# A two-block transformer kernel on eight cores: scales turned later in the narrow tiles, half 0's inverse turned later, the last stage put in another order

## The chip, the cores and the metric

The kernel runs on the 8 cores of one Trainium2 chip, as one program per core, without traffic between the cores. Each core has TensorE (PE, with its weight loads PEld), VectorE (DVE), ScalarE (ACT), GpSimd (POOL) and SyncE (SP), which only issues DMAs here. The time is that of the slowest core in device microseconds; the kernel before has a median of 335.83 us over three runs (335.63 to 336.03).

## The reference, cut to what matters

Tokens are 4 x 1024 x 128. Two blocks follow each other; each adds an attention and a feed-forward to x, both fed with the layer norm of x.

```
xn = layernorm(x); t = rmsnorm(xn) * rms_w                       # block 0
q, k, v = t @ wq, t @ wk, t @ wv                                 # 8 heads of 64
out = softmax(q k^T / 8, causal) v * sigmoid(t @ w_gates)
x  += out @ wo + sigmoid(xr @ W_r^T) * (relu(xk @ W_k^T)^2 @ W_v^T)
xn = layernorm(x)                                                # block 1
q, k, v = silu(causal depthwise conv of 4 taps of xn @ W_in)     # 4 heads of 32; q, k normalised
alpha, beta, og = sigmoids of xn @ W_ctrl + b_ctrl
for each token:                                                  # state 32 x 32 per head
    state = alpha * (state - beta * (state k) k^T) + beta * v k^T
    read  = rmsnorm(state q);  attn = og * (read @ W_out + b_out) * ramp
x += attn + gelu(xn @ bin(w1)^T + b1) @ bin(w2)^T + b2           # weights binarised by rows
```

## The kernel before, in words

A core handles 8 tiles of 128 tokens of one batch entry (one core of a pair holds masked padding in front) and stores the last four tiles. Each engine has its own program, with all order written out by hand; they meet only through semaphores, and each engine takes its instructions strictly in its own order.

**Block 0** is a loop over slots p = 0 to 33 (L1621 on TensorE, L1016 on ScalarE, L2213 on VectorE). A slot p below 32 is one pair of heads of one tile, four slots a tile. Tiles 0 to 3 (p below NARROW = 16) are the narrow ones, with at most 512 keys and double-buffered scores. For a pair TensorE makes the scores (L1541), VectorE the negated maxima (L2198), ScalarE exp with its sum (L1000), TensorE turns the weights (L1527), VectorE and ScalarE copy the turned weights of one head each (L2065, L991), and TensorE multiplies by the values (L1565) into bank 5. In a tile's first following slot (`last_of`), VectorE makes the scale of each row, gate over sum, spread to 128 x 512 as gsb (L2179); TensorE turns it (L1580), ScalarE copies it to Rn (L1009), VectorE multiplies bank 5 by it (L2190). One slot later (`out_of`) TensorE multiplies by wo (L1594) and VectorE adds to X (L2172). Between these, `extras(2p)` and `extras(2p+1)` run small pieces of other work by slot number k: the block-0 feed-forward (QUAD, L413), the projections of the second half (k = 25, 27, 29, 31), the turn of the binarised weights (33, 35), and block 1 for the first half of the tokens, half 0 (FRONT, L421; SOLVE_ROWS, L426). GpSimd's program lies in one line from L479 to L686: feed-forward shifts, binarisation of w1 and w2 (L519 to L529), the product of the convolution's taps with W_in (L534), clearing of buffers, then the gates and decays of block 1.

**Block 1** is a chunked form of the recurrence. A half is 4 tiles x 4 heads = 16 units of 128 tokens, in blocks of 32. kk products (L1280) times decays give Lc; VectorE inverts the unit lower triangles of order 16 by 15 dependent rows (L2085), `solve_turn` (L2102) turns the result into Tc and Zc, `solve_spread` (L2112) places Tc in the wide Tx. Two triangles are merged to one of 32 by `b_y` = Bx Z, `b_zy` = Tx Y (L1314, L1321) and VectorE's `b_join` (L1956), which rewrites Tx. `b_w` (L1329) applies the inverse to values and keys; `b_ab` (L1356) and `b_maps` (L1983, L891) give for every block of 32 a map Ax and an addend Bc, and `b_state` (L1372 on TensorE, L2005 on VectorE) runs the chain state = Ax state + Bc, 16 steps a half, TensorE and VectorE in turn. For half 1 `b_pw` (L1337, P times W), `b_mo` and `b_ms` (L1382) give the reads, in three parts (READS, L429), which VectorE normalises (`b_read` and the rest) and `b_turn_out`, `b_out` finish. Half 1's own front (l_conv, f_control, f_tokens, f_gam, f_keys, f_kk, f_decay) and its feed-forward (f_hidden, b_ffn_out) run in `after_attention` (L939 ScalarE, L1441 TensorE; VectorE from L2229), beside the chain of half 0. St, Tx and other wide buffers lie in memory that block 0 used; GpSimd clears them and counts in back_zero.

Of the kernel before, what the change touches and what calls it, by code (L numbers as in the profile page):

```python
# [13 lines left out]
P = 128  # L14
# [8 lines left out]
def build(nc, A, out):  # L23
# [28 lines left out]
    with ExitStack() as ctx:  # L52
# [15 lines left out]
        for family, steps in {  # L68
            "conv": [f"conv1_{k}" for k in (2, 1, 0)] + [f"conv{i}_done" for i in (1, 2, 0)],
            "conv_v": [f"conv2_{x}{k}" for k in (2, 1, 0) for x in ("m", "")],  # L70
            "join": ["T_ready", "Z_ready", "Tx_ready"]
# [18 lines left out]
            "Y_ready": [f"Y{c}_ready" for c in "ab"],  # L90
# [322 lines left out]
        QUAD = {"k0": 1, "relu0": 2, "er0": 3, "xn1": 4, "turn1": 5, "turned1": 6, "v2_0": 8, "fo0": 9, "eg1": 10, "values1": 12,  # L413
# [63 lines left out]
        def _(g):  # L477
# [54 lines left out]
            g.wait_ge(S("taps_loaded"), 16)  # L532
            g.wait_ge(S("sign_ready"), 3)
            g.tensor_tensor(taps[:, :, :, :], taps[:, :, :, :],  # L534
                            w_in[:, :].rearrange("p (i d) -> p i d", i=3).unsqueeze(2).to_broadcast([P, 3, 4, D]), ALU.mult).then_inc(S("bin_step"), 1)
# [131 lines left out]
            clear(Px, 4)  # L667
            front_conv(0)
# [13 lines left out]
            g.wait_ge(S("Dt_ready"), count("Dt_ready", 1))  # L682
# [6 lines left out]
        def _(act):  # L689
# [183 lines left out]

            def b_join(s):
# [64 lines left out]
            def after_attention():  # L939
                b_join(0)  # L940
                first_root(rstd[:, CH:], ve[:, CH:], rms2[:, CH:], 4)
# [8 lines left out]
                b_first(1)  # L950
                f_sigmoids(1, 6, 3)
                f_decay(1, 1)
# [3 lines left out]
                f_sigmoids(1, 9, 3)  # L956
                l_squares(0)
                b_join(1)
# [76 lines left out]
        def _(pe):  # L1035
# [222 lines left out]
            def b_ffn_out(s, g):  # L1258
                wait(s, "h3_ready")
# [20 lines left out]
            def f_kk(s, heads, x=0):  # L1280
# [4 lines left out]
                elif x:  # L1285
                    wait_small(s, "qT_ready", "acc_ready")
# [1085 lines left out]
```

## Time and profile before

| | us |
|---|---|
| median of 3 runs | 335.83 |
| the profiled execution | 335.85 |
| its span (slowest core, 0) | 334.1 |
| spans of the eight cores | 330.2 to 334.1 |
| PE busy | 270.1 (81%) |
| DVE busy | 207.4 (62%) |
| ACT busy | 135.3 (40%) |
| POOL busy | 68.3 (20%) |

The chain of work that ended last is 60% TensorE, 22% VectorE, 9% ScalarE and 5% issue. Busy time of TensorE is modelled and does not mean that it runs at its peak. A wait is shown at the instruction that waited and names what released it; "issue" is time in which nothing that the profile shows was waited for.

### The profile page before, as it was taken

The page shows a single profiled execution, that of the slowest core. Times are in us where ns is not written, and L with a number is a line of the kernel's source. Part 1 is how long each engine was busy: PE and PEld are TensorE (multiplying, and loading weights), DVE is VectorE, ACT ScalarE, POOL GpSimd, SP SyncE. Part 2 cuts the span into 40 slices and gives each one's busy share as a digit, 9 for nine tenths or more (in the row PEclk, how much of TensorE's full clock was granted, in tenths as well). Part 3 has the DMA queues.
Part 4 walks back from the last instruction along what each step waited for, and adds up shares of the span by engine and source line. Part 5 has one row for each costly group of instructions (what it writes and reads, how often), then busy time and mean ns, then how long its engine had stood idle before and what let it go on. Part 6 is the DMA issues. An engine that isn't in the chain of part 4 may idle for free.

```text
span 334.1 us, 6607 instructions; the slowest of 8 cores (330.2 to 334.1 us)
## 1 busy us (share of the span) xinstructions
PE 270.1 (81%) x2597; PEld 189.8 (57%) x2597; DVE 207.4 (62%) x478; ACT 135.3 (40%) x315; POOL 68.3 (20%) x70
## 2 busy tenths in 40 slices
PE   0398779979589889999899999976975897598873
PEld 0244465446355566577567766666763365597761
DVE  2625544673735367497955589996674688673455
ACT  1223431524333546649544544472153338025101
POOL 2200120000980100093503000040042107510000
PEclk9999975969859999999999999997998599799855
DMA  4880000000000000000000000000000000000001
GB/s 117 186 194 1 2 1 0 2 0 0 2 0 0 2 0 4 0 2 2 0 2 3 3 2 1 2 0 2 0 0 4 2 1 0 2 0 4 2 2 32
DMA packets 9566, 4.84 MB, mean 14 GB/s; under 512 B 5184, under 2 KB 9152, under 8 KB 9536
## 3 DMA queue, kind: packets, MB, share of 16 engines
q1 hardware_dynamic: 9536, 4.42, 5.6%
q8 instruction: 21, 0.34, 0.5%
q14 instruction: 9, 0.07, 0.1%
HBM read 4.15 MB, written 0.26 MB: 13 GB/s over the span
## 4 chain that ended last, share of the span: by engine, by line
PE 60%; DVE 22%; ACT 9%; issue 5%; DMA 2%; POOL 1%; SPq 0%; ACTq 0%; DVEq 0%
PE ps_all L1554 8%; PE ps_all L1574 8%; PE ps_all L1537 7%; PE ps_all L1305 6%; PE ps_all L1139 5%; PE ps_all L1192 4%; PE ps_all L1605 3%; DVE nb L2203 3%; PE ps_all L1379 2%; ACT Pbuf L1005 2%; ACT PT L996 2%; DVE terms L2088 2%; DVE gsb L2186 2%; PE ps_all L1091 2%; DMA X<-in_L_attn_tokens_dram 2%
## 5 line engine op out<-in xcount | busy, mean ns | idle before, releaser
L2203 DVE TENSOR_REDUCE nb<-ps_all 128x1 f32<-128x128 f32 (+7 forms) x64 | 45.4, 751 | 21.2 <-PE ps_all L1561 21.0
L1574 PE MATMUL ps_all<-PT,V 128*64 128x128 f32 x576 | 40.4, 286 | 10.2 <-ACT PT L996 9.9
L1537 PE MATMUL ps_all<-ident,Pbuf 128*128 128x128 f32 x288 | 46.7, 291 | 2.2 <-ACT Pbuf L1005 1.4
L2070 DVE COPY PT<-ps_all 128x384 f32<-128x384 f32 (+3 forms) x48 | 25.3, 554 | 36.4 <-PE ps_all L1537 36.2
L1005 ACT ACTIVATE Pbuf<-ps_all,nb 128x128 f32<-128x128 f32 (+7 forms) x64 | 46.9, 743 | 1.8 <-DVE nb L2203 1.7
L996 ACT ACTIVATE PT<-ps_all 128x384 f32<-128x384 f32 (+3 forms) x48 | 21.9, 488 | 59.3 <-PE ps_all L1537 59.2
L1574 PEld LDWEIGHTS ps_all<-PT,V 128*64 128x64 f32 x576 | 32.5, 141 | 18.1 <-issue 17.3
L1554 PE MATMUL ps_all<-K,Qp 64*128 64x512 f32 (+3 forms) x192 | 41.4, 537 | 0.1
L1537 PEld LDWEIGHTS ps_all<-ident,Pbuf 128*128 128x128 f32 x288 | 32.6, 146 | 9.3 <-issue 5.0
L1554 PEld LDWEIGHTS ps_all<-K,Qp 64*128 64x128 f32 x192 | 16.5, 193 | 15.4 <-issue 14.4
L1379 PEld LDWEIGHTS ps_all<-St,Qp 128*128 128x128 f32 x62 | 13.0, 244 | 11.5 <-DVE St L2009 7.8
L1192 PE MATMUL ps_all<-x1T_last,taps 128*128 128x512 f32 x24 | 15.3, 748 | 1.6 <-DVE Lc L1945 0.9
L1379 PE MATMUL ps_all<-St,Qp 128*128 128x32 f32 x62 | 13.5, 304 | 2.3 <-DVE St L2009 2.3
L2088 DVE TENSOR_TENSOR terms<-Tt,Lt 128x2 f32<-128x2 f32 (+14 forms) x30 | 14.7, 491 | 0.4
L510 POOL TENSOR_TENSOR ce<-cy 128x512 f32<-128x512 f32 x2 | 2.1, 1039 | 57.0 <-ACT cy L716 57.0
L2009 DVE TENSOR_TENSOR St<-ps_all,Bc 128x32 f32<-128x32 f32 x31 | 5.9, 190 | 12.5 <-PE ps_all L1379 11.8
L1013 ACT ACTIVATE Rn<-ps_all 128x512 f32<-128x512 f32 x8 | 4.8, 598 | 21.4 <-PE ps_all L1589 21.3
L1005 ACT ACTIVATION_READ_ACCUMULATOR Pbuf<-ps_all,nb 128x1 f32 x64 | 13.3, 208 | 0.0
L2062 DVE COPY K<-ps_all 128x512 f32<-128x512 f32 x8 | 5.5, 692 | 12.2 <-PE ps_all L1139 12.2
L1561 PEld LDWEIGHTS ps_all<-causal,identb 128*128 128x128 bf16 x64 | 3.7, 98 | 15.8 <-issue 15.3
L781 ACT ACTIVATE ce<-ce 128x512 f32<-128x512 f32 x15 | 9.5, 631 | 7.8 <-DVE ce L1868 7.4
L1605 PE MATMUL ps_all<-wo_sb,xT_OT 128*128 128x128 f32 x64 | 11.1, 331 | 0.7 <-DVE eg L1725 0.7
(260 smaller groups left out, 476.5 us busy)
## 6 DMA issues: line engine op xcount, KB each, us to landing
taps<-taps_dram SPq DMA_DIRECT2D x1, 768.0 KB, 5.6
X<-in_L_attn_tokens_dram SPq DMA_DIRECT2D x2, 256.0 KB, 4.2
hT<-in_L_ffn_w_dram SPq DMA_DIRECT2D x2, 256.0 KB, 6.1
kqT<-in_L_attn_wv_dram SPq DMA_DIRECT2D x1, 256.0 KB, 4.3
wq_sb<-in_L_attn_wq_dram SPq DMA_DIRECT2D x1, 256.0 KB, 5.1
wk_sb<-in_L_attn_wk_dram SPq DMA_DIRECT2D x1, 256.0 KB, 6.4
wo_sb<-in_L_attn_wo_dram SPq DMA_DIRECT2D x1, 256.0 KB, 6.9
Tt<-unit_dram SPq DMA_DIRECT2D x1, 256.0 KB, 5.6
```

Source lines behind the costliest of these rows:

```text
L996: act.activation(turned_weights(p, 1)[:, first * P:last * P], turn_bank(part)[:, 0:(last - first) * P], ACT.Copy).then_inc(S("PTb_copied"), 1)
L1005: act.activation(weights_of(p, hh)[:, 0:W], heads_banks(p, hh)[:, 0:W], ACT.Exp, bias=nb[:, u:u + 1], accum_out=rs[:, u:u + 1]).then_inc(S ...
L1192: ins = pe.matmul(bank(qkv_bank(1, i)), taps[:, i, k, :], x1T_last[:, k:k + CH * P], start=(k == 0), stop=(k == 3))
L1305: return pe.matmul(bank(at)[:, c:c + m], lhs[:, i, :], flat[:, i * n:i * n + m], start=True, stop=True)
L1379: pe.matmul(state_bank(s), Ax[:, n % NB, n // NB, :], St[:, state_before(s, n), :], start=True, stop=True).then_inc(S(f"AS{n}_done"), 1)
L1537: ins = pe.transpose(turn_bank(part)[:, (j - first) * P:(j - first + 1) * P], weights_of(p, hh)[:, j * P:(j + 1) * P], ident[:, :])
L1554: pe.matmul(heads_banks(p, hh)[:, c * 512:c * 512 + w], Qp[r, tile, pair, :], K[r, pair, c * 512:c * 512 + w], start=True, stop=False)
L1574: ins = pe.matmul(bank(5)[64 * hh:64 * hh + 64, pair * P:(pair + 1) * P], V[:, j, (2 * pair + hh) * E:(2 * pair + hh + 1) * E], turned_wei ...
L1605: ins = pe.matmul(out_bank(tile)[:, 0:P], OT[:, pair * P:(pair + 1) * P], wo_sb[:, pair, :], start=(pair == 0), stop=(pair == PAIRS - 1))
L2070: v.tensor_copy(turned_weights(p, 0)[:, first * P:last * P], turn_bank(part)[:, 0:(last - first) * P]).then_inc(S("PTa_copied"), 1)
L2088: v.tensor_tensor(part, Tt[:, 0:i, :, 0:i].rearrange("p c b j -> p b c j"), Lt[:, 0:i, :, i].rearrange("p j b -> p b j").unsqueeze(2).to_b ...
L2203: v.tensor_reduce(nb[:, u:u + 1], heads_banks(p, hh)[:, 0:W], AX.X, ALU.max, negate=True).then_inc(S("max_ready"), 1)
```

## The change

- In the narrow tiles TensorE turns the scales behind the product of the last pair with the values (and ahead of the next turn of weights), and ScalarE copies them behind the two exps of the slot. The mixed output and gates of the block-0 feed-forward go from k = 8 to k = 9 on TensorE.
- GpSimd waits with the binarisation until the scales of tile 2 are made (gs_ready 3). The product of the taps goes from there to behind the first clearing. St is cleared as soon as all weights are turned, and the last diagonal waits for Z_ready in place of Dt_ready.
- Half 0: `solve_turn(0)` goes from k = 64 to k = 65, behind the last tile's scaled rows; both halves' spread of Tc to Tx goes from VectorE to ScalarE (`b_inverse`). `b_y(0, (0,))` goes behind the last attention_out.
- After the attention all three programs are in another order. On TensorE: kk of half 1 ahead of `b_ab(0)`; state steps of half 0 between single taps and hidden products; both merges of half 1 between states 8 and 15; the feed-forward output behind the second `b_w` (it waits for Pc_ready); P times W two units a step in half 1's chain; reads and outputs at its end. VectorE and ScalarE follow.

```diff
@@ GpSimd
             g.wait_ge(S("alpha_ready"), 2)
+            g.wait_ge(S("gs_ready"), 3)
...
-            g.wait_ge(S("taps_loaded"), 16)
-            g.wait_ge(S("sign_ready"), 3)
-            g.tensor_tensor(taps[:, :, :, :], taps[:, :, :, :], ...
...
             clear(Px, 4)
+            g.wait_ge(S("taps_loaded"), 16)
+            g.tensor_tensor(taps[:, :, :, :], taps[:, :, :, :], ...
...
-            g.wait_ge(S("x1_done"), TILES)
+            g.wait_ge(S("PT_turned"), turned_before(NP))
+            g.memset(St[:, :, :], 0.0).then_inc(S("back_zero"), 1)
             g.wait_ge(S("conv1_done"), count("conv1_done", 1))
-            g.memset(St[:, :, :], 0.0).then_inc(S("back_zero"), 1)
...
-            g.wait_ge(S("Dt_ready"), count("Dt_ready", 1))
+            g.wait_ge(S("Z_ready"), count("Z_ready", 1))
@@ ScalarE
+            def b_inverse(s):
+                act.wait_ge(S("back_zero"), 3)
+                spread(s, Tx[:, :, :], Tc[:, :, :], "Tx_ready", "T_ready")
...
+                if k == 65:
+                    b_inverse(0)
...
-                b_join(0)
                 first_root(rstd[:, CH:], ve[:, CH:], rms2[:, CH:], 4)
+                b_join(0)
...
+                f_decay(1, 1)
                 f_sigmoids(1, 6, 3)
-                f_decay(1, 1)
...
+                b_inverse(1)
+                b_join(1)
                 l_squares(0)
-                b_join(1)
...
-                if last_of(p) is not None and p < NP:
+                if last_of(p) is not None and NARROW < p < NP:
                     copy_scales(last_of(p))
...
                     exponentials(p, 1)
+                if last_of(p) is not None and p <= NARROW:
+                    copy_scales(last_of(p))
@@ TensorE
             def b_ffn_out(s, g):
-                wait(s, "h3_ready")
+                wait(1, "Pc_ready")
...
-                    wait_small(s, "qT_ready", "acc_ready")
+                    wait_small(s, "qT_ready", "h3_ready")
@@ TensorE, after_attention, as it is now
+                b_y(0, (1,)); f_xn(1); b_zy(0, (0,)); l_conv(1); f_control(1); b_zy(0, (1,)); f_tokens(1, (1,))
+                b_w(0, 0); f_gam(1); f_keys(1, (1,)); f_kk(1, range(H1)); l_conv(2, (0, 1)); b_ab(0, 0)
+                l_conv(2, (2, 3)); f_decay(1); b_state(0, 0); l_conv(0, (0,)); b_state(0, 1); l_conv(0, (1,))
+                b_state(0, 2); l_conv(0, (2,)); b_state(0, 3); f_tokens(1, (2,)); l_conv(0, (3,)); b_state(0, 4)
+                f_hidden(1, 0); b_state(0, 5); f_hidden(1, 1); b_state(0, 6); f_hidden(1, 2); b_state(0, 7)
+                f_hidden(1, 3); b_state(0, 8); b_y(1, (0,)); b_state(0, 9); b_y(1, (1,)); b_state(0, 10)
+                f_tokens(1, (0,)); b_state(0, 11); b_zy(1, (0,)); b_state(0, 12); b_state(0, 13); b_zy(1, (1,))
+                b_state(0, 14); b_w(1, 1, (0,)); b_state(0, 15); f_keys(1, (0,)); f_kk(1, range(H1), 1)
+                b_w(1, 1, (1,)); b_ffn_out(1, 0); b_ab(1, 1); b_ffn_out(1, 1 to 3)
+                # b_state(1, n): n 0 to 7 with b_pw(1, (2n, 2n + 1)), n 10 with b_mo, n 11 to 13 with b_ms(1, 0 to 2)
+                # then b_ms(1, 3), b_turn_out and b_out of parts 0, 1, 2
@@ TensorE, slots
+                if last_of(p) is not None and p <= NARROW:      # behind weighted_values(p - 1)
+                    turn_scales(last_of(p))
@@ VectorE
-                if k == 64:
+                if k == 65:
                     solve_turn(0)
-                    solve_spread(0, (0, 1))
-                if k == 65:
-                    solve_spread(0, (2, 3))
@@ VectorE, after f_xn(1), as it is now
+            b_join(0, (0,)); l_clamp(1); f_control(1); f_silu(1, (1,)); b_join(0, (1,)); f_alpha(1); f_sums(1)
+            b_w(0, (0,)); f_norm(1); b_w(0, (1,)); f_kk(1, 1); solve_start(1, 1); rows 1 to 4; b_maps(0, 0)
+            row 5; l_clamp(2); row 6; b_state(0, 0); row 7; state 1; row 8; state 2; f_silu(1, (2,)); row 9; state 3
+            row 10; state 4; l_clamp(0); state 5; row 11; state 6; row 12; state 7; rows 13, 14; state 8; row 15
+            solve_turn(1); state 9; f_silu(1, (0,)); state 10; f_gam_t(1); states 11, 12; l_query_sums(); state 13
+            b_join(1, (0,)); l_query_norm(); state 14; b_join(1, (1,)); state 15; l_query_kk(); b_maps(1, 1)
+            # half 1: states 0 to 2; b_residual; 3, 4; b_pw a; 5 to 8; b_pw b; 9; b_values_out; b_bias; 10 to 12
+            # b_read(0); 13; b_read_squares(0); 14; b_read_sums(0); b_read(1); b_read_norm(0); then as before
```

## Rows read from the trace of the kernel before

**Rows 1.** The page, part 2: granted TensorE clock in 40 slices of 8.35 us, in tenths.

```profile
PEclk9999975969859999999999999997998599799855
```

**Rows 2.** Waits of PE, 36 to 120 us: waiting line, releaser, us, times, longest.

```profile
PE ps_all L1589 <- DVE gsb L2186: 7.4, 3, 4.4
```

**Rows 3.** Timeline, narrow tiles: start us, us, engine, line, operation [idle before <- releaser].

```profile
43.31 1.55 DVE L2186 TENSOR_TENSOR gsb<-rinv,G 128x512 f32<-128x512 f32 x1
...
51.13 1.23 PE L1554 MATMUL ps_all<-K,Qp 64*128 64x256 f32 x4
...
68.73 0.66 PE L1589 MATMUL ps_all<-ident,gsb 128*128 128x128 f32 x4 [1.70 <-DVE gsb L2186]
...
72.32 1.65 PE L1554 MATMUL ps_all<-K,Qp 64*128 64x384 f32 x4
...
89.75 2.60 DVE L2186 TENSOR_TENSOR gsb<-rinv,G 128x512 f32<-128x512 f32 x1
...
92.27 1.27 DVE L2203 TENSOR_REDUCE nb<-ps_all 128x1 f32<-128x512 f32 x2
...
94.64 0.68 ACT L1005 ACTIVATE Pbuf<-ps_all,nb 128x512 f32<-128x512 f32 x1
...
97.27 1.91 PE L1139 MATMUL ps_all<-TT,wq_sb 128*128 128x512 f32 x2
```

**Rows 4.** Timeline, end of the attention, half 0's inverse, half 1's convolution.

```profile
226.93 0.44 DVE L2106 TENSOR_SCALAR Tc<-Dt,masks 128x256 f32<-128x256 f32 x1
...
227.75 0.71 DVE L2109 STREAM_TRANSPOSE Zc<-Tc 128x512 f32<-128x512 f32 x1
...
233.11 0.29 DVE L2174 TENSOR_TENSOR X<-X,ps_all 128x128 f32<-128x128 f32 x1 [2.33 <-PE ps_all L1605]
...
239.59 3.70 PE L1192 MATMUL ps_all<-x1T_last,taps 128*128 128x512 f32 x8 [0.69 <-ACT x1T_last L781]
```

**Rows 5.** Timeline, from the sums of the gates to Lc of half 1.

```profile
250.29 1.12 PE L1227 MATMUL ps_all<-laG,masks 128*128 128x512 f32 x2 [1.04 <-POOL laG L551]
...
254.58 0.33 PE L1362 MATMUL ps_all<-Wv,Kd 32*32 32x64 f32 x11 [1.85 <-issue]
...
259.59 0.37 PE L1294 MATMUL ps_all<-kqT 32*32 32x32 f32 x17 [2.17 <-issue]
...
260.05 0.69 DVE L1945 TENSOR_TENSOR Lc<-ps_all,gam_b 128x512 f32<-128x512 f32 x1 [2.68 <-PE ps_all L1294]
```

**Rows 6.** Groups by line, DVE, 260.7 to 286.7: the rows of the solve.

```profile
L2088 DVE TENSOR_TENSOR terms<-Tt,Lt 128x2 f32<-128x2 f32 (+14 forms) x15 | 8.1, 537 | 0.1
L2092 DVE TENSOR_REDUCE Tt<-terms 128x2 f32<-128x2 f32 (+14 forms) x15 | 4.9, 327 | 0.5
```

**Rows 7.** Timeline, the turn of half 1's inverse.

```profile
283.17 1.35 DVE L2106 TENSOR_SCALAR Tc<-Dt,masks 128x256 f32<-128x256 f32 x1
283.21 1.07 POOL L551 TENSOR_TENSOR decI<-dec,masks 128x512 f32<-128x512 f32 x1 [2.39 <-DVE Dt L2103]
...
284.44 1.44 DVE L2107 TENSOR_SCALAR Tc<-Dt,masks 128x256 f32<-128x256 f32 x1
...
285.92 0.71 DVE L2109 STREAM_TRANSPOSE Zc<-Tc 128x512 f32<-128x512 f32 x1
```

**Rows 8.** Timeline, feed-forward output, second W, first state of half 1.

```profile
288.36 3.35 PE L1261 MATMUL ps_all<-w2T,hT 128*128 128x128 f32 x16
...
302.76 2.00 PE L1305 MATMUL ps_all<-Rv,Tx 128*128 128x128 f32 x16
...
311.49 0.36 PE L1379 MATMUL ps_all<-St,Qp 128*128 128x32 f32 x2
```

**Rows 9.** Timeline, state chain and the end.

```profile
316.63 0.64 PE L1379 MATMUL ps_all<-St,Qp 128*128 128x32 f32 x2 [0.28 <-DVE St L2009]
...
325.07 0.19 DVE L2009 TENSOR_TENSOR St<-ps_all,Bc 128x32 f32<-128x32 f32 x1 [1.30 <-PE ps_all L1379]
...
331.82 0.29 DVE L2055 TENSOR_TENSOR res<-acc,rdn 128x128 f32<-128x128 f32 x1
```

More of the change, by code:

```diff
@@ L667, in _ @@
             clear(Px, 4)
+            g.wait_ge(S("taps_loaded"), 16)
+            g.tensor_tensor(taps[:, :, :, :], taps[:, :, :, :],
+                            w_in[:, :].rearrange("p (i d) -> p i d", i=3).unsqueeze(2).to_broadcast([P, 3, 4, D]), ALU.mult).then_inc(S("bin_step"), 1)
             front_conv(0)
@@ L1442, in after_attention @@
                 b_y(0, (1,))
-                b_zy(0)
                 f_xn(1)
+                b_zy(0, (0,))
                 l_conv(1)
                 f_control(1)
-                b_w(0, 0, (0,))
+                b_zy(0, (1,))
                 f_tokens(1, (1,))
-                b_w(0, 0, (1,))
+                b_w(0, 0)
                 f_gam(1)
-                b_ab(0, 0)
                 f_keys(1, (1,))
                 f_kk(1, range(H1))
-                for k in range(4):
-                    l_conv(2, (k,))
-                    b_state(0, k)
@@ L1457, in after_attention @@
-                for k in range(4):
-                    l_conv(0, (k,))
-                    b_state(0, 4 + k)
-                f_decay(1)
+                l_conv(2, (0, 1))
+                b_ab(0, 0)
+                l_conv(2, (2, 3))
+                f_decay(1)
+                b_state(0, 0)
+                l_conv(0, (0,))
+                b_state(0, 1)
+                l_conv(0, (1,))
+                b_state(0, 2)
+                l_conv(0, (2,))
+                b_state(0, 3)
+                f_tokens(1, (2,))
@@ L1461, in after_attention @@
+                l_conv(0, (3,))
+                b_state(0, 4)
+                f_hidden(1, 0)
+                b_state(0, 5)
+                f_hidden(1, 1)
+                b_state(0, 6)
+                f_hidden(1, 2)
+                b_state(0, 7)
+                f_hidden(1, 3)
                 b_state(0, 8)
-                f_tokens(1, (2,))
-                f_hidden(1, 0)
+                b_y(1, (0,))
                 b_state(0, 9)
-                f_hidden(1, 1)
+                b_y(1, (1,))
@@ L1478, in after_attention @@
-                b_ffn_out(1, 3)
-                b_y(1)
-                b_zy(1)
                 f_keys(1, (0,))
-                b_w(1, 1, (0,))
                 f_kk(1, range(H1), 1)
                 b_w(1, 1, (1,))
+                b_ffn_out(1, 0)
                 b_ab(1, 1)
-                b_pw(1)
+                for g in range(1, CH):
+                    b_ffn_out(1, g)
                 for n in range(CH * NB - 1):
                     b_state(1, n)
-                    if n == 3:
+                    if n < GH // 2:
+                        b_pw(1, (2 * n, 2 * n + 1))
+                    if n == 10:
@@ L1623, in _ @@
                     scores(those)
-                if last_of(p) is not None and p < NP:
+                if last_of(p) is not None and NARROW < p < NP:
                     turn_scales(last_of(p))
@@ L1630, in _ @@
                     turn_scales(last_of(p))
+                if out_of(p) is not None:
+                    attention_out(out_of(p))
                 if p == NP + 1:
                     b_y(0, (0,))
-                if out_of(p) is not None:
-                    attention_out(out_of(p))
                 extras(2 * p)
@@ L2231, in _ @@
             f_xn(1)
[L2232 removed]
+            b_join(0, (0,))
             l_clamp(1)
@@ L2235, in _ @@
             f_silu(1, (1,))
-            b_w(0, (0,))
+            b_join(0, (1,))
             f_alpha(1)
             f_sums(1)
+            b_w(0, (0,))
+            f_norm(1)
             b_w(0, (1,))
-            f_norm(1)
-            b_maps(0, 0)
             f_kk(1, 1)
             solve_start(1, 1)
-            solve_rows(1, (1, 2, 3))
+            solve_rows(1, (1, 2, 3, 4))
+            b_maps(0, 0)
+            solve_rows(1, (5,))
+            l_clamp(2)
+            solve_rows(1, (6,))
```

103 lines of the change are left out of this document (39 added, 64 removed).

## The prediction, made before the changed kernel was timed

> **What bounds the kernel now.** I read the page first: the granted clock in tenths [rows 1] is 9 in most slices and falls to 5 to 7 in slices 6, 8, 10, 12, 32 and the last two. Those slices are not where TensorE has most to do but where it has just waited. Then the waits of TensorE in the narrow half of the attention (36 to 120 us) [rows 2]: one kind costs most, the turn of the scales (L1589), 7.4 us over three tiles. Then the timeline around each of them [rows 3], around the end of the attention [rows 4], and through the last stage [rows 5, 7, 8, 9]. The bound changes: TensorE with stalls up to 118 us, VectorE at the end of the attention, a chain of convolution, gates and sums up to Lc at 260.7, VectorE's solve to 286.6, products of TensorE to 311.5, and at the end the state chain and VectorE's reading of it.
>
> The profiled execution took 335.85 us, 334.1 of them span; the median of the three runs is 335.83, so a sum made on the profile carries over as it is. Below, times of the changed kernel are written on the clock of the profile before, as if nothing ahead of the place had moved; the gains of successive places add.
>
> **Scales behind the value products, narrow tiles.** At the boundaries p = 4, 8, 12, 16 TensorE turned gsb before it turned the last pair's weights, so everything behind stood until VectorE had gsb; ScalarE stood in the same way in copy_scales. The same instructions are issued afterwards (four transposes, one copy), only later. What is late next is exp of the new tile's first pair, and for some followers the copy of the scales, now behind both exps.
> - p = 12: gsb ran 2.60 us and ended at 92.35 [rows 3]; next to it on GpSimd lay the binarisation. The new wait for gs_ready 3 keeps that off. At the 0.69 us of another tile (p = 8's, ending as L1589 starts at 68.73), and with the add ahead of it also freed of its neighbour (0.7 us), gsb ends at 89.85. The first maximum takes 0.65 (half of 1.27), then two exps of 0.68 and 0.2 of read-out each, then the copy of the scales 0.6: 92.9, when project may start, which started at 97.27 [rows 3]. Gain 4.4, and 0.2 as less of the queue is left behind it: 4.6.
> - p = 8: L1589 was at 68.73 after 1.70 us idle, the scores of the next pair at 72.32 [rows 3]. Now the value products fill that time and exps end at 70.5, which those scores wait for: 1.8.
> - p = 4: gsb ended at 44.86, the scores two slots on came at 51.13 [rows 3]. The mixed output moves to k = 9 and takes the same 3.8 us; from my replay scores start at 50.3, and a 0.7 us wait behind them goes: 1.5.
> - p = 16: not in rows 2. The exps come 0.5 us sooner, but turn_binarised(0) now waits for the copy of the scales behind two exps of 640 columns: 0.
> Sum 7.9. Bounds: at most the 7.4 of rows 2 plus about 5 that the half clock cost between 44 and 99 us, 12; at least 4, if only p = 12 pays. The binarisation now runs about 90 to 97.5 and the tap products land near 103 us; VectorE's work there reads PSUM. I count nothing.
>
> About this neighbour the Trainium skill, page "SBUF — State Buffer", section "Who interferes with whom", says that a VectorE instruction with two SBUF inputs is held up by a GpSimd instruction that reads SBUF, and so is a copy or tensor_scalar in a two-port mode, whichever started second standing for the whole of the other. Here the trace agrees: gsb 2.60 against 0.69, Tc 1.35 next to decI against 0.44 alone [rows 3, 4, 7]. By it decI, ogr and the bias, now behind Z_ready, would still hold up the inverse's later copies by at most one such instruction; the sum then would be 1 us higher.
>
> **Half 0's inverse behind the last rows.** Before: rows end at 226.2, the turn gives Zc at 228.46, two copies, OT, the add at 233.11, the half-1 convolution at 239.59 [rows 4]. Now OT runs at 226.2, attention_out at 227.0, Zc ends at 229.2, the add is at 229.2. From add to xn turned took 4.4 us before; both b_y now end near 233.9, the same time, so f_xn is at 233.9, the first b_zy fills x1T's copy, the convolution starts at 236.3 to 236.5. Gain 3.1. The four 0.4 us copies of Tx leave VectorE; on ScalarE they cost 4 x 0.63 and end at 231, before the first b_zy wants them. Hidden; uncovered they would cost 1.2 us.
> TensorE then is full: convolution 3.7, control 1.1, second b_zy 1.9, tokens 0.6, both b_w 3.8, so the sums of gates start at 248.1 against 250.29 [rows 5]: of 3.1, 2.2 stay.
>
> **To Lc.** b_ab moves behind kk. Before, b_ab and kk together stood 1.85 and 2.17 us in "issue" (nothing in the profile waited for) [rows 5], on all cores alike. These bursts of 256 small instructions seem to outrun the supply of instructions. I let kk keep one such stall, b_ab keep one off this path. Keys at 249.3 (kn), kT 250.5, kk 1.25 + 2.0, Lc 0.7: Lc ends at 254.7 against 260.74 [rows 5]. Total so far in this stage 6.0. Without the stall 8; with kk late as before 3.
>
> **Lc to Z_ready.** Before 25.9 us (260.74 to 286.63) [rows 5, 7], mostly rows: 8.1 + 4.9 us and 30 gaps [rows 6]. Now VectorE also has b_maps(0) (2.3 us) in here, queued behind rows 1 to 4 and waiting for AB_done, which is behind two taps and b_ab with its stall: loss 1.1 waiting (3.3 at half clock) and 2.3 work. The second SiLU waits for ScalarE's sigmoids behind b_maps and b_first: 1.5. Against that, six of its fifteen state additions go behind (0.19 each), and Tc loses its neighbour: 1.35 + 1.44 to 0.44 each, 1.9 [rows 4, 7]. Replay: 26.6. Z_ready at 281.3, gain 5.3 (4 to 8).
>
> **Z_ready to the second W.** Before 18.1 (286.63 to 304.76) [rows 7, 8], 3.35 of it half of the feed-forward output [rows 8], which goes behind W. In its place stand states, the in-order wait of kk for the last state of half 0, and VectorE's two joins with the query norm between them. Replay 17.4, and 1 for an issue stall in kk: 18.4. Gain so far 5.0.
>
> **W to the end.** The feed-forward output (3.8 us warm) fills the gaps before and after b_ab, and P times W goes into the chain, two products of two passes a step at 0.12 a pass, as W's sixteen took 2.00. First state before at W + 6.7 (311.49) [rows 8]; now ScalarE's row of Wv, Px, Bc, Ax sets it: W + 5.3. Gain 1.4. Chain: 13.8 us for 15 steps (to St at 325.26) [rows 8, 9]; at 0.69 a step plus 1.1 for Ov and bias together, 0.4 for read and residual and 0.9 for half clock late in it (0.64 of TensorE a step instead of 0.41 [rows 9]), 12.8. Gain 1.0. But the three reads, which were partly inside the chain, now all stand behind it: before 6.85 from the last St to res (325.26 to 332.1) [rows 9], now VectorE's queue of sums, norms, three outs comes to 9.1. Loss 2.3. Sum of this part: 0.1 gain.
>
> **Total** 7.9 + 5.0 + 0.1 = 13.0: 335.85 - 13.0 = 322.8. I say 323.
>
> **Rivals.**
> A. The forecast: 323 (318 to 328 as its own range).
> B. The attention pays, the last stage does not: VectorE's in-order waits (b_maps behind a half-clock tap pair, SiLU, joins) eat its 5. For it: every one of these waits stands at the head of an engine on the path, and the solve cannot start its next row. Against it: Lc itself comes 6 earlier. 335.85 - 7.9 = 328 (to 331).
> C. More than I count: TensorE stays at the high clock over the boundaries (rows 1's slices 6, 8, 10) and no issue stall in kk: 5 and 2 to 3 more, 315. For it: a state product that took 0.64 at the low clock took 0.36 at the high one [rows 8, 9]. Against: two exps still stand ahead of TensorE at each boundary.
> D. Slower than before: thinning. The last stage deals TensorE's work out singly between VectorE's rows; it keeps the low clock from Lc on. One stretch: from Lc to the end TensorE is busy about 50 us, of which 25 now at full clock. If these double and two thirds are uncovered, 17 is lost against 13 gained, 340. It decides from about 20 us more at half clock. Against: hidden and taps still come in pairs, and before this pattern ran at the full clock at 267 to 287 [rows 1].
> E. The scales' move does nothing, as exps of the new tile were the bound all along: 5.0 + 0.1 gained, 330.7. Against: in rows 3 the exps themselves wait for gsb, which leaves VectorE ahead of the maxima.
>
> **From this to the numbers.** A 0.5, B 0.2, C 0.17, E 0.06, D 0.03, something unnamed and small on either side 0.04. Range 314 to 331: C and B inside, D and half of E out. No change can be told within 0.2% (0.7 us). Faster 0.94, same 0.02, slower 0.04.
>
> **What would show it.** L1589's wait in the narrow half under 2 us, gsb of tile 2 at 0.7; project(1, 0) 4 to 5 us sooner than 97.3. The scale copy ahead of project not the new long wait. The half-1 convolution 11 us sooner than 239.6 (7.9 + 3.1); Lc about 14 sooner; Z_ready 13; the first state of half 1 about 14; the step 0.69 while P times W is in it; nine us from last St to res. Wrong: stalls of issue gone or tripled, Tc still at 1.3, clock slices of 5 through the last stage, or the forecast's gain at p = 12 under 3.

## The result and the profile after

The changed kernel takes 317.23 us (median of 4 runs, 315.92 to 321.66) against 335.76 of the kernel before (335.63 to 336.03): 0.9434, 95% interval 0.9397 to 0.9472, 18.5 us faster. Forecast was 323 (314 to 331). Run again later, on the chip of the last three experiments (e6, e11, e12), it stood at 0.9508 (0.9460 to 0.9555); those three are compared with that one. The other experiments ran on other chips, and as one kernel's two ratios differ by 0.0074, 2.5 us, smaller differences between chips are read from the stretches below and not from the times. Here and below a median is of all executions, but a ratio, and a gain in us that stands with it, leaves out executions in a slower state of a die, and the rows e10 and e12 of the table come from such slower executions.

The profiled execution took 317.87 us, 316.1 of them span on the slowest core, core 1. The page after (each digit one fortieth of the span) answers [rows 1]:

```profile
span 316.1 us, 6605 instructions; the slowest of 8 cores (306.9 to 316.1 us)
PE   0498779989888899998999999869876972989964
PEclk9999976999999999999999999997995997599965
```

Counted from nought, slices 5 and 6 are the only low ones left in the narrow tiles; before, 5, 6, 8, 10 and 11 were low (the prediction's 6, 8, 10, 12 misread the row). TensorE's waits there, 36 to 120 us of core 1, answer [rows 2]:

```profile
PE ps_all L1592 <- ACT PT L1004: 6.6, 10, 0.8
PE ps_all L1607 <- DVE gsb L2188: 0.2, 1, 0.2
```

The turn of the scales (L1607, once L1589) waited 7.4 us and waits 0.2, on core 0 as well. The timeline around p = 12 answers [rows 3]:

```profile
80.91 0.69 DVE L2188 TENSOR_TENSOR gsb<-rinv,G 128x512 f32<-128x512 f32 x1
80.94 0.88 PE L1592 MATMUL ps_all<-PT,V 128*64 128x128 f32 x12 [0.73 <-ACT PT L1004]
81.75 0.66 PE L1607 MATMUL ps_all<-ident,gsb 128*128 128x128 f32 x4
81.77 1.47 POOL L523 TENSOR_TENSOR hT<-hT,alpha 128x128 f32<-128x128 f32 x4 [5.73 <-DVE gsb L2188]
83.09 1.13 PE L1149 MATMUL ps_all<-TT,wq_sb 128*128 128x512 f32 x2 [0.25 <-ACT Rn L1021]
```

gsb takes 0.69 instead of 2.60, the value products fill its time, GpSimd starts behind it, and the first projection of the second half of the tokens (project, L1149, once L1139) comes at 83.09 instead of 97.27, and at 79.02 on core 0: 14 to 18 us sooner, where I counted under 8. The reason stands in the clock. First core 0 before, then core 0 after, in stretches of 8 us, the last of before only up to the start of project (behind the length of the stretch stands TensorE's busy time; the granted clock, 1 for 2.4 GHz and 0.5 for 1.2, is the third number from the end):

```profile
44.00:52.00 8.00, 6.52 (x31) 5.12 (x31) 2.21 (x5) 1.68 (x6) 1.76 (x2) 0.59 0.00 1
52.00:60.00 8.00, 7.30 (x34) 4.62 (x33) 4.15 (x11) 2.22 (x9) 0.00 (x0) 0.56 0.00 0
68.00:76.00 8.00, 6.62 (x32) 4.52 (x33) 4.87 (x9) 2.96 (x10) 0.00 (x0) 0.58 0.00 0
84.00:92.00 8.00, 4.03 (x36) 2.63 (x34) 6.28 (x7) 2.77 (x7) 7.84 (x9) 0.86 0.01 2
92.00:97.27 5.27, 4.14 (x23) 3.44 (x24) 1.54 (x3) 2.42 (x6) 5.27 (x6) 0.50 0.00 0
```

```profile
44.00:52.00 8.00, 7.48 (x54) 5.26 (x54) 5.11 (x12) 3.39 (x15) 0.00 (x0) 1.00 0.00 0
68.00:76.00 8.00, 7.27 (x63) 4.61 (x61) 4.72 (x8) 5.38 (x14) 1.04 (x1) 1.00 0.01 2
84.00:92.00 8.00, 7.16 (x54) 4.14 (x50) 3.63 (x6) 3.29 (x9) 7.97 (x8) 1.00 0.00 0
```

Behind the attention, core 1 of the changed kernel, against [rows 4, 5, 7 to 9]:

```profile
221.26 3.68 PE L1202 MATMUL ps_all<-x1T_last,taps 128*128 128x512 f32 x8
235.56 1.14 PE L1304 MATMUL ps_all<-kqT 32*32 32x32 f32 x112 [0.73 <-issue]
239.17 0.36 PE L1304 MATMUL ps_all<-kqT 32*32 32x32 f32 x16 [2.47 <-issue]
239.62 0.69 DVE L1965 TENSOR_TENSOR Lc<-ps_all,gam_b 128x512 f32<-128x512 f32 x1 [4.91 <-PE ps_all L1304]
265.83 0.44 DVE L2121 TENSOR_SCALAR Tc<-Dt,masks 128x256 f32<-128x256 f32 x1
266.18 0.43 DVE L2122 TENSOR_SCALAR Tc<-Dt,masks 128x256 f32<-128x256 f32 x1
266.64 0.71 DVE L2124 STREAM_TRANSPOSE Zc<-Tc 128x512 f32<-128x512 f32 x1
267.50 3.60 PE L1315 MATMUL ps_all<-Zc,Bx 128*128 128x128 f32 x16 [6.24 <-DVE Zc L2124]
275.81 1.95 PE L1315 MATMUL ps_all<-Yc,Tx 128*128 128x128 f32 x16
285.74 2.00 PE L1315 MATMUL ps_all<-Rv,Tx 128*128 128x128 f32 x16
292.92 0.41 PE L1389 MATMUL ps_all<-St,Qp 128*128 128x32 f32 x2
304.39 0.19 DVE L2029 TENSOR_TENSOR St<-ps_all,Bc 128x32 f32<-128x32 f32 x1 [0.68 <-PE ps_all L1389]
313.82 0.29 DVE L2075 TENSOR_TENSOR res<-acc,rdn 128x128 f32<-128x128 f32 x1
```

Cores of one execution differ by 4 us before and by 9 after, so I compare by stretch: the table gives, from the timelines of all eight cores, the median over the cores of each stretch's length in us. The landmarks are the start of project(1, 0), the start of half 1's convolution, the ends of Lc, of Zc and of the last W product, the start of half 1's first state product, the ends of the last St and of the last res.

```
                proj   ->conv   ->Lc   ->Z    ->W    ->S1   ->St   ->res
before         95.31  142.22  21.43  25.88  18.45   6.74  13.66   6.84
after          79.65  137.71  18.78  27.07  20.42   5.18  11.66   9.53
gained          15.7     4.5    2.7   -1.2   -2.0    1.6    2.0   -2.7
forecast         7.9     3.1    2.9   -0.7   -0.3    1.4    1.0   -2.3
again, after   79.12  138.34  18.24  27.00  20.46   5.18  11.67   9.54
e1_scales      82.34  142.38  21.00  25.54  18.86   6.74  13.44   6.86
e2_gpsimd      91.52  140.92  21.13  26.34  18.72   6.73  13.66   6.84
e3_fill        92.47  141.74  17.39  24.76  18.87  10.94  13.89   6.85
e4_front_half  78.41  141.06  20.72  25.96  18.83   6.73  13.66   6.84
e5_last_stage  95.33  139.16  18.77  27.21  20.48   5.18  11.67   9.54
e6_dt          79.85  138.38  18.81  29.16  22.54   5.18  11.96   9.54
e7_fill_solve  79.75  138.38  18.06  26.91  18.91   5.18  11.67   9.54
e9_fill_all    79.72  137.24  16.31  26.06  18.90   5.43  12.09  11.25
e10_opening    79.44  138.39  23.86  25.74  18.81   6.73  13.71   6.84
e11_two_short  80.11  137.26  16.31  26.05  16.78   5.20  11.61   9.54
e12_tail_light 80.75  137.25  16.31  26.08  16.78   5.20  11.45  10.11
```

The median core gained 21; the slowest, which the time goes by, 18, as core 1 kept one stretch at half clock at 43 to 53 us and has project at 83.09 where the seven others have 78.6 to 79.8.

### The profile page after: what moved, and what is told of

Read it like the earlier page. It is cut to its first block, busy times and chain, and to the rows that moved or that the text cites. A ratio compares the mean times of both kernels' runs of the same rounds, so it can differ in the third digit from the quotient of the medians.

```text
span 316.1 us, 6605 instructions; the slowest of 8 cores (306.9 to 316.1 us)
## 1 busy us (share of the span) xinstructions
PE 261.9 (83%) x2597; PEld 184.8 (58%) x2597; DVE 200.2 (63%) x470; ACT 141.0 (45%) x323; POOL 66.2 (21%) x70
## 4 chain that ended last, share of the span: by engine, by line
PE 57%; DVE 26%; ACT 9%; issue 5%; DMA 1%; POOL 0%; SPq 0%; ACTq 0%; DVEq 0%
PE ps_all L1572 9%; PE ps_all L1592 8%; PE ps_all L1315 7%; PE ps_all L1555 7%; PE ps_all L1149 5%; DVE terms L2108 3%; DVE nb L2205 3%; PE ps_all L1202 2%; DVE Tt L2112 2%; ACT PT L1004 2%; PE ps_all L1623 2%; ACT ce L781 2%; PE ps_all L1389 2%; ACT Pbuf L1013 2%; PE ps_all L1101 2%
## 5 line engine op out<-in xcount | busy, mean ns | idle before, releaser
L1592 PE MATMUL ps_all<-PT,V 128*64 128x128 f32 x576 | 39.0, 279 | 10.7 <-ACT PT L1004 10.4
L1555 PE MATMUL ps_all<-ident,Pbuf 128*128 128x128 f32 x288 | 44.5, 281 | 2.8 <-ACT Pbuf L1013 1.4
L1592 PEld LDWEIGHTS ps_all<-PT,V 128*64 128x64 f32 x576 | 31.7, 138 | 18.5 <-issue 17.6
L1572 PE MATMUL ps_all<-K,Qp 64*128 64x512 f32 (+3 forms) x192 | 40.2, 523 | 0.1
L1555 PEld LDWEIGHTS ps_all<-ident,Pbuf 128*128 128x128 f32 x288 | 31.5, 142 | 9.0 <-issue 5.2
L1315 PE MATMUL ps_all<-Zc,Bx 128*128 128x128 f32 (+3 forms) x64 | 12.3, 377 | 7.4 <-DVE Zc L2124 7.4
L1315 PEld LDWEIGHTS ps_all<-Zc,Bx 128*128 128x128 f32 x64 | 12.1, 292 | 7.6 <-issue 7.6
L2108 DVE TENSOR_TENSOR terms<-Tt,Lt 128x2 f32<-128x2 f32 (+14 forms) x30 | 15.6, 520 | 0.5
L1389 PEld LDWEIGHTS ps_all<-St,Qp 128*128 128x128 f32 x62 | 10.5, 205 | 7.9 <-DVE St L2029 6.4
L1202 PE MATMUL ps_all<-x1T_last,taps 128*128 128x512 f32 x24 | 13.7, 694 | 0.9 <-DVE Lc L1965 0.9
L1389 PE MATMUL ps_all<-St,Qp 128*128 128x32 f32 x62 | 12.2, 280 | 2.0 <-DVE St L2029 1.9
```

The costliest lines, as they stand in the source:

```text
L1202: ins = pe.matmul(bank(qkv_bank(1, i)), taps[:, i, k, :], x1T_last[:, k:k + CH * P], start=(k == 0), stop=(k == 3))
L1315: return pe.matmul(bank(at)[:, c:c + m], lhs[:, i, :], flat[:, i * n:i * n + m], start=True, stop=True)
L1389: pe.matmul(state_bank(s), Ax[:, n % NB, n // NB, :], St[:, state_before(s, n), :], start=True, stop=True).then_inc(S(f"AS{n}_done"), 1)
L1555: ins = pe.transpose(turn_bank(part)[:, (j - first) * P:(j - first + 1) * P], weights_of(p, hh)[:, j * P:(j + 1) * P], ident[:, :])
L1572: pe.matmul(heads_banks(p, hh)[:, c * 512:c * 512 + w], Qp[r, tile, pair, :], K[r, pair, c * 512:c * 512 + w], start=True, stop=False)
L1592: ins = pe.matmul(bank(5)[64 * hh:64 * hh + 64, pair * P:(pair + 1) * P], V[:, j, (2 * pair + hh) * E:(2 * pair + hh + 1) * E], turned_wei ...
```

## The experiments

Two theories stood against each other. I, the forecast's: what a boundary gives is the idle time taken out, since TensorE loses its clock there anyway. K, rival C of the prediction: each wait also sends TensorE to half clock behind it, and that stretch costs more than the wait.

**The parts of the attention alone.** e1_scales: only turn_scales and copy_scales move, and with them the mixed output, from k = 8 to 9.

```
-                if last_of(p) is not None and p < NP:
+                if last_of(p) is not None and NARROW < p < NP:
                     turn_scales(last_of(p))
...
                     weighted_values(p - 1)
+                if last_of(p) is not None and p <= NARROW:
+                    turn_scales(last_of(p))
```

> The kernel before with one part of the change alone: at the narrow tiles the scales are turned behind the value products, on TensorE and ScalarE. Theory I (the forecast's: what is gained is idle time taken out): 4 to 5.5 us, as the 2.60 us gsb beside the binarisation stays, so a ratio of 0.984 to 0.988. Theory K (each wait also cost a stretch at half clock behind it, which goes with it): 9 to 12 us, ratio 0.964 to 0.973, and the granted clock between 44 and 100 us at 1.0 in most windows where it was 0.50 to 0.59.

Measured 323.68 us, ratio 0.9624 (0.9565 to 0.9684), 12.7 us; 13.0 at project. The waits for the scales went from 7.4 to 2.7 us, 4.7 less, so idle time does not account for the 13.0. Theory I is out, K's 9 to 12 was low. Between 44 and 100 us only one stretch at half clock remains on core 0, behind the one long wait that is left, and that wait comes of the neighbour:

```profile
76.00:84.00 8.00, 4.94 (x24) 3.17 (x24) 6.33 (x7) 2.70 (x7) 7.92 (x5) 0.79 0.00 0
77.28 2.60 DVE L2190 TENSOR_TENSOR gsb<-rinv,G 128x512 f32<-128x512 f32 x1
79.93 1.03 PE L1591 MATMUL ps_all<-ident,gsb 128*128 128x128 f32 x4 [2.44 <-DVE gsb L2190]
```

With the binarisation running, gsb takes 2.60 us and the turn waits 2.44 even behind the value products.

e2_gpsimd: only the binarisation waits, and the tap products move.

```
             g.wait_ge(S("alpha_ready"), 2)
+            g.wait_ge(S("gs_ready"), 3)
```

> The kernel before with GpSimd's part alone: the binarisation waits for the third scales (gs_ready 3), the tap products stand later. Theory I: gsb of tile 2 falls from 2.60 to 0.7 us and the add ahead of it by 0.7, so 2 to 2.6 us, ratio 0.992 to 0.994. Theory K: the wait at tile 2 shortens from about 4 to under 2 us and the stretch at half clock at 90 to 100 us goes as well: 5 to 7 us, ratio 0.979 to 0.985. A third way: the binarisation, now later, costs something behind it, and the gain is under 1 us.

331.79 us, ratio 0.9851 (0.9799 to 0.9904): 5.0 us, twice theory I's, though the waits for the scales fell by only 2.6 us, from 7.4 to 4.8. Core 0:

```profile
88.36 0.69 DVE L2186 TENSOR_TENSOR gsb<-rinv,G 128x512 f32<-128x512 f32 x1
89.11 0.65 PE L1589 MATMUL ps_all<-ident,gsb 128*128 128x128 f32 x4 [1.78 <-DVE gsb L2186]
92.22 1.02 PE L1139 MATMUL ps_all<-TT,wq_sb 128*128 128x512 f32 x2
```

The wait at p = 12 is down to 1.78 us and project comes at 92.22 instead of 97.27; the granted clock from 92 to 100 us is 1.0 instead of 0.50, while the windows from 44 to 60 and 68 to 76 stay at 0.53 to 0.62.

**The clock by itself.** e3_fill_narrow keeps order and waits, and TensorE multiplies in the wait.

```
+                    fill(bank(6), (3, 3, 6, 1)[tile], 512)
                     pe.wait_ge(S("gs_ready"), tile + 1)
```

> The kernel before, order and waits unchanged, but TensorE runs 3, 3, 6 and 1 products of 512 columns, whose output nobody reads, while it waits for the scales of tiles 0 to 3. No idle time of the path is taken out. Theory I: no gain, 0 to 1 us slower. Theory K: the granted clock stays at 1.0 behind the boundaries and 4 to 9 us are gained, ratio 0.973 to 0.988, with scores and projections behind each boundary at the durations of the high clock.

334.42 us, ratio 0.9851 (0.9774 to 0.9928), 5.0 us. (A product of f32 shows in the trace as two passes, so 6 products are x12.) From 36 to 100 us the granted clock is 1.0 in every window of 8 us on three cores (1, 4 and 7); the other five keep one low stretch, before 60 us, and none behind it up to 100. Core 1, with its fillers at p = 12:

```profile
44.00:52.00 8.00, 5.81 (x51) 4.45 (x50) 3.66 (x9) 3.36 (x13) 0.00 (x0) 1.00 0.00 1
92.00:100.00 8.00, 7.16 (x62) 4.67 (x60) 4.44 (x8) 4.12 (x10) 1.81 (x1) 1.00 0.00 0
80.44 5.42 PE L1582 MATMUL ps_all<-K,ident 128*128 128x512 f32 x12 [0.22 <-DVE sq L1743]
85.69 0.60 PE L1596 MATMUL ps_all<-ident,gsb 128*128 128x128 f32 x4
```

So the clock is kept by work nobody needs, and project comes 2.8 us sooner on the median core though no idle time was taken out: at p = 12 the fillers even end 1.3 us behind gsb, which is there at 84.54 on core 1. That is K's mechanism shown. Its size is not: the fillers ran 2.8 + 2.8 + 5.4 and about 0.9 us, 11.9 in all, where the waits had been 7.4, so some 4.5 of what the clock gave back went into them. Behind project two large changes nearly cancel, and are the run's surprise (below): the convolution to Lc took 17.39 instead of 21.43, W to the first state 10.94 instead of 6.74.

**All but the last stage, and the last stage alone.** e4_front_half has the attention's two parts and the inverse by ScalarE; e5_last_stage leaves out the attention's two parts and has all the rest of the change, half 0's inverse included.

```
+            def b_inverse(s):
+                act.wait_ge(S("back_zero"), 3)
+                spread(s, Tx[:, :, :], Tc[:, :, :], "Tx_ready", "T_ready")
```

> The whole change but the last stage: scales, GpSimd's part, and half 0's inverse behind the last rows; behind the attention the instructions stand as before (the copies of half 1's inverse are ScalarE's). Forecast: 7.9 + 2.2 = 10.1 us, 325.7, and the last stage is worth 3 of the whole. Theory K: the attention gave 15 and half 0 another 2 to 3, 318 to 319, and the last stage is worth 0 to 2.

318.50 us, ratio 0.9453 (0.9397 to 0.9509): K's figure. The whole change, at 0.9434, lies within this interval.

> The change without its part in the attention: the scales at the narrow tiles and GpSimd's binarisation stand as before, half 0's inverse and the last stage as after. Forecast: 3.1 + 2.0 = 5.1 us over both, ratio 0.985. Theory K with the parts as first measured (scales 12.7, GpSimd 5.0, the two with half 0's inverse 18.4, all of it 18.5): 1 to 3 us, ratio 0.991 to 0.997.

334.38 us, ratio 0.9938 (0.9912 to 0.9964): 2.1 us, not 5.1, and within K's 1 to 3.

**The opening of the last stage.** e10_opening adds to e4 the root ahead of the join and the turn of xn ahead of the products with the inverse, up to the sums of gates.

```
+                first_root(rstd[:, CH:], ve[:, CH:], rms2[:, CH:], 4)
                 b_join(0)
-                first_root(rstd[:, CH:], ve[:, CH:], rms2[:, CH:], 4)
...
-                b_zy(0)
                 f_xn(1)
+                b_zy(0, (0,))
                 l_conv(1)
                 f_control(1)
+                b_zy(0, (1,))
```

> The change up to the sums of gates of half 1: attention, half 0's inverse, and the opening of the last stage (root ahead of the joins, first the turn of xn, then one half of the product with the inverse, the convolution, the other half); from b_ab on all as before. Forecast's step: the convolution starts 2 to 4 us sooner behind the attention than with the front part alone, and the sums of gates 2 us sooner, 316.5, ratio 0.939. If the opening gives all that the last stage has to give: equal to the changed kernel or up to 1 us faster, 316 to 317. If the reordering from b_ab on is worth the forecast's 3 (Lc 2.9 sooner by one stall of issue), it stands 2 to 3 us behind the changed kernel, 319 to 320.

319.44 us, ratio 0.9505 (0.9480 to 0.9531): 2.4 us behind the changed kernel as first measured, level with it as run again. The stretches tell more. The convolution comes 2.7 us sooner behind project (138.39 against 141.06 in e4), and on the median core the stretch to Lc takes it all back (23.86 against 20.72). Core 0, then core 6:

```profile
234.24 0.45 PE L1372 MATMUL ps_all<-Wv,Kd 32*32 32x64 f32 x11 [2.46 <-issue]
233.03 1.47 PE L1372 MATMUL ps_all<-Wv,Kd 32*32 32x64 f32 x128 [1.27 <-DVE Wv L2015]
```

b_ab (L1372) still stands ahead of kk, its operand Wv is now late by 1.27 us, and on core 0 it stalls another 2.46 and kk 2.26. On core 6 b_ab does not stall and kk stalls only 0.29, and there the stretch is 18.89. So what the opening loses again is the wait for Wv and the stalls, which differ from core to core; with kk ahead of b_ab, as in the changed kernel, the median is 18.78.

**GpSimd's last products.** e6_dt is the changed kernel with one wait as before.

```
-            g.wait_ge(S("Z_ready"), count("Z_ready", 1))
+            g.wait_ge(S("Dt_ready"), count("Dt_ready", 1))
```

> The changed kernel with one wait as before: GpSimd starts its last products at Dt_ready, not at Z_ready. Forecast's step: Tc's two halves take 1.35 and 1.44 us again instead of 0.44 and 0.43, Z_ready comes 1.9 us later and so does the end, 319, ratio 0.949. Rival: GpSimd's products, now 2 us sooner, are waited for later, and the end moves by under 1 us.

322.61 us, ratio 0.9553 (0.9513 to 0.9592) against 0.9508 for the changed kernel beside it. The intervals overlap; the stretches of the median core are apart: Lc to Z 29.16 against 27.00, and Z to W 22.54 against 20.46. Core 1:

```profile
263.06 1.35 DVE L2121 TENSOR_SCALAR Tc<-Dt,masks 128x256 f32<-128x256 f32 x1
264.32 1.44 DVE L2122 TENSOR_SCALAR Tc<-Dt,masks 128x256 f32<-128x256 f32 x1
266.66 3.59 PE L1315 MATMUL ps_all<-Zc,Bx 128*128 128x128 f32 x16 [8.17 <-DVE Zc L2124]
275.51 3.60 PE L1315 MATMUL ps_all<-Yc,Tx 128*128 128x128 f32 x16
```

The forecast's 1.9 is there (2.2), and as much again behind it (2.1). On core 1 TensorE idled 8.17 us instead of 6.24, stayed at half clock longer, and one more product of 16 passes took 3.60 instead of 1.95. The Trainium skill, page "SBUF — State Buffer", section "Who interferes with whom", says that a VectorE tensor_scalar in a two-port mode and GpSimd lock each other out for a whole instruction. The trace agrees: 1.35 and 1.44 us beside GpSimd's product, as in [rows 7], against 0.44 and 0.43 without it.

**Fillers in the changed kernel.** e7_fill_solve puts ten products of 512 columns into TensorE's 6.24 us ahead of the inverse; e9_fill_all adds the attention's end and the chain and its tail.

```
                 b_state(0, 8)
+                fill(bank(0), 10, 512)
                 b_y(1, (0,))
```

> The changed kernel with ten products of 512 columns ahead of half 1's first product with the inverse, where TensorE stood 6.24 us for VectorE's solve; nobody reads their output. Theory K: the two products of 16 passes take 1.95 us each instead of 3.60, the second W comes 3 us sooner, 314.3 (ratio to the kernel before 0.935). Theory I: no gain, or 0 to 1 us lost as the products end after the inverse is there.

315.23 us, ratio 0.9399 (0.9354 to 0.9444). The interval overlaps the changed kernel's, so the gain is read from the stretch: Z to W 18.91 instead of 20.42, half of what K said, since the ten ran 8.83 us and ended 2.3 us past the inverse.

> As the last one, with such products at two more places: two of 384 columns on either side of the last attention output (waits of 1.19 and 1.12 us), and two to twelve of 128 columns in each gap of the last six steps of the state chain and of the reads behind it. Theory K: b_y of half 0 3.8 us instead of 5.12, of which 1 counts, and the tail from last state to last result 7.5 to 8.5 instead of 9.5: 312 to 313.5. Theory I, or where the fillers delay what they stand ahead of: the step of the chain grows from 0.69 to 0.75 or more and the tail stays at 9.5, 314 to 316.

313.09 us, ratio 0.9335 (0.9305 to 0.9364). The granted clock is a row of nines with one 8 in it, but the tail grew to 11.25. On core 6:

```profile
PEclk9999989999999999999999999999999999999999
304.87 2.84 PE L1270 MATMUL ps_all<-x1T_last,ident 128*128 128x128 f32 x24
306.04 0.29 DVE L2083 TENSOR_TENSOR rdn<-rd,rrs 128x128 f32<-128x128 f32 x1
307.55 0.27 PE L1427 MATMUL ps_all<-ident,rdn 128*128 128x128 f32 x1
```

rdn is there at 306.33; the turn, fast as it is now (0.27), stands behind a filler until 307.55.

e11_two_short keeps the fillers at the attention's end, takes seven for the solve, and none behind.

```
+                if p == NP + 1:
+                    fill_k(bank(0), 2)
                 if out_of(p) is not None:
                     attention_out(out_of(p))
                 if p == NP + 1:
+                    fill_k(bank(0), 2)
                     b_y(0, (0,))
...
+                fill(bank(0), 7, 512)
```

> The changed kernel with fillers at the end of the attention (two of 384 columns on either side of the last attention output) and ahead of half 1's product with the inverse, seven of 512 there, as ten ran 2.3 us past the inverse; none in the chain or behind it. Theory K: clock at 1.0 up to the chain, the two b_y of half 1 at 1.95 us and starting within 0.3 us of the inverse; 5.5 to 6.5 us ahead of the changed kernel, 311, ratio 0.925. If the stall in kk is a matter of where the code's blocks of 256 instructions end, it is gone on all cores here too, as the same 8 passes stand ahead of it. Theory I: equal to the changed kernel.

312.46 us, ratio 0.9255 (0.9214 to 0.9296), against 0.9508 for the changed kernel beside it: 8.5 us faster by the ratios, 7.0 by the medians. Core 0:

```profile
253.18 6.26 PE L1270 MATMUL ps_all<-x1T_last,ident 128*128 128x512 f32 x14
258.80 0.71 DVE L2138 STREAM_TRANSPOSE Zc<-Tc 128x512 f32<-128x512 f32 x1
259.65 1.94 PE L1325 MATMUL ps_all<-Zc,Bx 128*128 128x128 f32 x16 [0.21 <-DVE Zc L2138]
261.65 1.95 PE L1325 MATMUL ps_all<-Zc,Bx 128*128 128x128 f32 x16
```

The seven products end just ahead of the inverse, TensorE waits 0.21 us, both halves of b_y take 1.95, Z to W is 16.78: 3.7 less than in the changed kernel, 1.7 less than before. The attention's end gives 1.1, Lc 1.9, the stretch to Z 1.0 (b_ab and the taps ahead of b_maps at full clock).

> As the last one, with one or two passes' worth of filler in the gaps behind the chain, each shorter than its gap (1, 3, 2, 2, 2, 5 and 2 products of 128 columns where the run with fillers everywhere had up to 12 and ran 1 to 2 us late). Theory K: the last turn and output take 0.27 and 0.39 us instead of 0.48 and 0.80, the tail is 8.5 to 9 instead of 9.5, so 0.5 to 1 us ahead of the last one, ratio 0.922. Rival: VectorE sets that tail, and each filler that is late costs what it gains: 0 to 0.5 us slower than the last one.

311.10 us, ratio 0.9197 (0.9163 to 0.9232). By time it is as good as e11 or a little better; its tail is not: 10.11 against 9.54. What the light fillers gain in the chain (0.16) they lose behind it (0.57), which is what the rival expected. Whether its lower ratio is more than chance stays open; nothing in the stretches supports it.

> The changed kernel itself, on the same chip as the next three, as their measure: 317, ratio 0.943. Its stall in kk ahead of Lc should again be there on most cores (2.2 to 2.5 us) and gone on one or two.

319.45 us, ratio 0.9508: 2.2 us over the first measurement by median. The convolution to Lc took about 19 on four cores, 16.3 on three and 17.7 on one.

## Why the prediction was right, and where it was not

The sign was right and the time fell into the range; the point was 5.8 too high, and 317.23 lies below the 318 to 328 that the forecast gave as its own range, nearer to the 315 of rival C. That it came this close is in part luck: the attention gave 7.8 more than the sum had, one step of the last stage lost 1.7 more, and one core with a stray stretch at half clock took back some 3 us of the time. Step by step:

- **Narrow boundaries, 7.9: measured 15.7, the step that failed.** The order of events was as told: gsb at 0.69, L1589's 7.4 us gone, project then waiting for the scales' copy. The term that was mis-sized is the price of the half clock, "about 5" in the bound and nothing in the sum; 15.7 lies above that bound of 12 as well. It could be read from the trace of before. On core 0 the windows above hold 16 x (1 - clock) us each at half clock, and the last one all its 5.27: 27.8 together up to project. With TensorE's busy share in each that is 22.6 us of work, and half of it, 11.3, is the estimate of what the clock cost. From the burst of projections ahead of the first changed boundary (25.88 before, 24.05 after) to project, core 0 took 71.4 us before and 55.0 after, 16.4 less. Without those 11.3, about 5 are left for the idle time, which is all that theory I counts and less than the 7.9 I had given it. By the Trainium skill, "TensorE: Matmul & The Clock Gate", section "Terms", the penalty of low-clock time at half rate is half of it, 13.9 by all of the 27.8, which is high as it counts the idle share too; an estimate from the page's rule. Against rival C I had held that "two exps still stand ahead of TensorE at each boundary": they do, and are short enough.
- **The GpSimd neighbour at p = 12**: mechanism right, 5.0 us by itself (e2) instead of some 2.6, for the same reason. 1.3 of it came behind project, where the stretch at half clock used to last until 100 us.
- **Half 0's inverse, 3.1: right, but not by the inverse alone.** The table's 4.5 holds two things. From the start of the last turn of the scales to the convolution the median core took 16.38 us before, 16.05 in e4, 13.36 in e10, 13.38 in e5 and 12.70 in the changed kernel (13.31 when run again). So the inverse's move by itself gave 0.3, and the root ahead of the joins and xn ahead of b_zy, which I had inside the same step, the rest of 3.0 to 3.7. The other 0.8 lies in the attention: e2, which leaves the inverse alone, also has the convolution 1.3 sooner behind project, as the half clock behind project is gone.
- **To Lc, 2.9 more: 2.7.** Right, with the one stall in kk (2.47 on core 1) kept, as said; half 0's b_ab did not stall on any core. Two of the prediction's sums here come out a little sooner than written: its terms from 236.4 on put the sums of gates at 247.5, not 248.1, and those from the keys put Lc at 254.5, not 254.7.
- **Lc to Z, -0.7: -1.2.** Tc at 0.44 and 0.43 as said, and e6 prices it. The taps ahead of b_ab ran at half clock (3.75 us for 4 passes, against 1.98 for the next 4 on core 1), which I had priced only as a chance.
- **Z to W, -0.3: -2.0, a second miss.** I moved the feed-forward products away from TensorE's wait for the solve and did not ask what covers it: 6.24 us idle, then b_y at half clock, 3.60 instead of 1.95 for each half, at a place where before b_y stood behind 3.35 us of that work. I had even named the half clock as rival D, for another stretch. e11 shows the price: 3.7 us.
- **W to first state, 1.4: 1.6. Chain, 1.0: 2.0. Tail, -2.3: -2.7.** Right in kind. The step is 0.69 with P times W in it; the half clock late in the chain touched only the last three steps on core 0.

So 15.7 of the 20.5 us that the stretches of the table add up to come from the attention ahead of project, and by the estimate above some two thirds of these are the clock. From the convolution to the end the median core took 93.7 us before, 92.8 after (91.3 when run again) and 91.9 in e4, which leaves the last stage in its old order. From the convolution on, the new order thus gave nothing that these runs can show, where I had 2.0; it is good only once TensorE is kept at its clock, 85.6 in e11.

Of the rivals, C had the mechanism of the attention (its other half, no stall in kk, held on one core), and B was half right: the attention pays and the last stage does not, though not for the VectorE waits that B named. D's loss to the half clock came in one place, Z to W, and cost 2 us and not 17. E is out: the scales' move alone gave 12.7 (e1).

## What to carry to other kernels

Price a stall of TensorE twice: the idle time, and half of the busy time in the low-clock stretch behind it, window by window; in this kernel the second was, by the estimate above, about twice the first. When work is moved away from the front of a wait, look at what then covers the wait. Where nothing useful can, a few products that nobody reads, shorter than the gap, are worth it; longer than the gap they cost what they overrun, and behind a chain whose pace VectorE sets they gain nothing.

## What the runs showed of the hardware beyond what I had expected

- **The stall in a burst of small products moves when code is put ahead of the burst.** In the changed kernel kk stalls after product 112 on most cores, and with the same code not at all on core 2. With 8 passes of filler ahead of it (e9, e11, e12) the convolution to Lc is 16.3 us on all 24 cores; without, 18.7 to 19.4 on most and 16.3 on some. In e3, with 26 passes ahead, b_ab of half 0 has no stall and that of kk is under 0.9 us on every core instead of 2.2 to 2.6 (the stretch is down from 21.43 to 17.39), and half 1's b_ab, which has none on any core of any other run, now has on all eight:

```profile
293.81 1.43 PE L1362 MATMUL ps_all<-Wv,Kd 32*32 32x64 f32 x125 [0.78 <-ACT Wv L781]
297.23 0.30 PE L1362 MATMUL ps_all<-Wv,Kd 32*32 32x64 f32 x3 [1.99 <-issue]
297.46 5.41 PE L1305 MATMUL ps_all<-Wv,Qp 128*128 128x128 f32 x32
```

  On core 1, 2 us of stall and P times W at a lower clock behind it: 5.41 us for 32 passes, where core 0 of the kernel before took 3.79 (but cores 3 and 5 there 5.41 too, without a stall). Counting TensorE's products and weight loads from its first in order of start, the stalls stand at number 3772 (b_ab) and 4027 (kk) before, at 3771 (kk) in the changed kernel, and at 4027 (kk) and 5052 (half 1's b_ab) in e3. In kernels with different code they thus come at the same places, which lie 256 or a multiple of it apart to within one; so the place in the stream of instructions decides where a stall can come, though not whether it does on a given core. That fetching of code is the cause is argued from this spacing, not shown by itself; no run had the burst with its code already there.
- **A stall by a neighbour can cost double**: on the median core, e6's 2.2 us of VectorE's time brought 2.1 more through the clock.
